# Router of an attention-plus-experts block: top four by max and max_index, tile sums on TensorE, table first, LayerNorm statistics moved

## The edit

The router's top four is taken from raw logits with `max` (eight largest of a row) and `max_index`, tile by tile, before the last own tile is copied out; the softmax is then an exponential of 32 differences a row, not of 256 values. One 1,024-wide comparison makes the four one-hot tables in bf16. The running sum over tiles moves from VectorE to TensorE, as eight more matmuls in `pe_ranks`. The block count is a shift instead of eight comparisons. The work for the indices of the second expert of a pair (`widx`) and the weights `w4` leaves `route_places` and comes after the table, as `route_weights`. LayerNorm statistics of tiles 13, 14 and 15 move from ScalarE to VectorE, behind the table; tile 11 moves to ScalarE; half of the copies out of tiles 13 to 15 move to VectorE. On GpSimd the attention weights wait for tile 8 instead of tile 6, piece 3 comes behind the first gather, and piece 4 behind the second gather. `run_tensor`, the order of TensorE's instructions, stays.

In the diff below, code of `route_places` that only moved is cut; the old bodies of `route_top4` and `route_places` are in the listing above.

```diff
 
 
     def ln_evac_act(i, half):
-        return i >= NT or (half == 1 and i % 2 == 1)
-
-
-    ACT_STATS = (10, 12, 13, 14, 15)
+        if i < NT:
+            return half == 1 and i % 2 == 1
+        return i < 13 or half == 1
+
+
+    ACT_STATS = (10, 11, 12)
 
     def ln_mean_count(i):
         return sum(1 for j in range(i + 1) if j not in ACT_STATS)
 
 
     def tmp_of(i):
-        return i if i < NTMP else (1, 2, 3, 0, 2, 3, 0, 2, 3)[i - NTMP]
+        return i if i < NTMP else (1, 2, 3, 0, 1, 2, 3, 2, 3)[i - NTMP]
 
...
+    def logits(tb):
+        return PA[2][:, 288:320] if tb == NT - 1 else PA[3][:, tb * 32:(tb + 1) * 32]
+
     def pe_logits(tensor, tb):
         if tb == 0:
             tensor.wait_ge(gate_in, 16)
         pe_x_ready(tensor, tb)
         for k in range(KD):
-            mm = tensor.matmul(out=PA[3][:, tb * 32:(tb + 1) * 32], lhsT=xcols(k, tb * P, P),
+            mm = tensor.matmul(out=logits(tb), lhsT=xcols(k, tb * P, P),
                                rhs=gateb[:, k * 32:(k + 1) * 32],
                                start=(k == 0), stop=(k == KD - 1))
-        if tb == NT - 1:
+        if tb >= NT - 2:
             mm.then_inc(rt_pe, 1)
+
 
     def pe_ranks(tensor):
         tensor.wait_ge(rt_m, 1)
-        tensor.matmul(out=PA[2][:, 0:256], lhsT=trib[:], rhs=r_m[:], start=True, stop=False)
-        tensor.matmul(out=PA[2][:, 0:256], lhsT=onesb2d[:], rhs=r_mc[:, 0:256], start=False, stop=True)
-        tensor.matmul(out=PA[2][:, 256:288], lhsT=onesb2d[:], rhs=r_mc[:, 256:288],
-                      start=True, stop=True).then_inc(rk_pe, 1)
+        tensor.matmul(out=PA[2][:, 0:288], lhsT=trib[:], rhs=r_m[:], start=True, stop=False,
+                      skip_group_check=True)
+        for n in range(1, 9):
+            mm = tensor.matmul(out=PA[2][:, 32 * n:288], lhsT=onesb2d[:], rhs=r_m[:, 0:288 - 32 * n],
+                               start=False, stop=(n == 8), skip_group_check=True)
+        mm.then_inc(rk_pe, 1)
 
...
-            if i == NT:
+            if i == NT + 1:
                 scalar.wait_ge(rt_sub, 1)
-                scalar.activation(out=r_w[:], in_=r_w[:], func=AF.Exp).then_inc(rt_ex, 1)
+                scalar.activation(out=r_m4[:], in_=r_m4[:], func=AF.Exp).then_inc(rt_ex, 1)
...
                 if (u, v) == (0, 0):
-                    scalar.wait_ge(rt_tab, 1)
+                    scalar.wait_ge(rt_wx, 1)
                 act_q(scalar, u, v)
...
+    def route_pick(vector, tb):
+        if tb == 0:
+            vector.wait_ge(rt_pe, 1)
+        if tb == NT - 1:
+            vector.wait_ge(rt_pe, 2)
+        top = r_v8[:, tb * 8:(tb + 1) * 8]
+        vector.max(out=top, in_=logits(tb))
+        vector.drain()
+        vector.max_index(out=r_i8[:, tb * 8:(tb + 1) * 8], in_max=top, in_values=logits(tb))
+
+
     def route_top4(vector):
+        vector.wait_ge(rt_in, 32)
+        vector.drain()
+        e4 = r_e4[:].rearrange("p (a j) -> p a j", j=4)
+        vector.tensor_copy(out=e4, in_=r_i8[:].rearrange("p (a j) -> p a j", j=8)[:, :, 0:4])
+        top = r_v8[:].rearrange("p (a j) -> p a j", j=8)
+        vector.tensor_tensor(out=r_m4[:].rearrange("p (a j) -> p a j", j=4), in0=top[:, :, 0:4],
+                             in1=top[:, :, 0:1].to_broadcast([P, 8, 4]), op=ALU.subtract).then_inc(rt_sub, 1)
+        vector.memset(r_m[:, 256:288], 0.0)
+        vector.drain()
+        s4832 = [P, 4, 8, 32]
+        vector.tensor_tensor(out=r_oh[:].rearrange("p (j a e) -> p j a e", j=4, a=8),
+                             in0=rtc[:, 0:32].unsqueeze(1).unsqueeze(1).to_broadcast(s4832),
+                             in1=r_e4[:].rearrange("p (a j) -> p j a", j=4).unsqueeze(3).to_broadcast(s4832),
+                             op=ALU.is_equal)
+        vector.drain()
+        vector.tensor_tensor(out=r_m2[:], in0=r_oh[:, 0:512], in1=r_oh[:, 512:1024], op=ALU.add)
+        vector.drain()
+        vector.tensor_tensor(out=r_m[:, 0:256], in0=r_m2[:, 0:256], in1=r_m2[:, 256:512],
+                             op=ALU.add).then_inc(rt_m, 1)
+
+    def route_places(vector):
         s832 = [P, 8, 32]
-        iota = rtc[:, 0:32]
-        vector.wait_ge(rt_pe, 1)
-        vector.wait_ge(rt_in, 32)
-        lg = PA[3][:, 0:256].rearrange("p (a b) -> p a b", b=32)
-        vector.tensor_reduce(out=r_mx[:], in_=lg, axis=AX.X, op=ALU.max)
-        vector.drain()
-        vector.tensor_tensor(out=v3(r_w), in0=lg, in1=inner(r_mx[:], s832), op=ALU.subtract).then_inc(rt_sub, 1)
+
+        vector.wait_ge(rk_pe, 1)
+        vector.tensor_scalar(out=r_ni[0][:], in0=PA[2][:, 256:288], scalar1=127.0, scalar2=None, op0=ALU.add)
+        vector.drain()
+        vector.tensor_scalar(out=r_ni[1][:], in0=r_ni[0][:], scalar1=7, scalar2=None, op0=ALU.logical_shift_right)
+        vector.drain()
+        vector.tensor_copy(out=r_nb[:], in_=r_ni[1][:])
+        vector.drain()
+        vector.tensor_scalar(out=r_fl[:, 0:32], in0=r_nb[:], scalar1=1.0, scalar2=None, op0=ALU.is_le)
+        vector.tensor_scalar(out=r_fl[:, 32:64], in0=r_nb[:], scalar1=-2.0, scalar2=0.0, op0=ALU.add, op1=ALU.max)
+        vector.drain()
+        for n in range(5):
+            st = 1 << n
+            src = (r_fl if n == 0 else r_sc[n % 2])[:].rearrange("p (a b) -> p a b", b=32)
+            dst = r_sc[1 - n % 2][:].rearrange("p (a b) -> p a b", b=32)
+            vector.tensor_copy(out=dst[:, :, 0:st], in_=src[:, :, 0:st])
+            vector.tensor_tensor(out=dst[:, :, st:32], in0=src[:, :, st:32], in1=src[:, :, 0:32 - st], op=ALU.add)
+            vector.drain()
+        fc, lc = r_sc[1][:, 0:32], r_sc[1][:, 32:64]
+        vector.tensor_tensor(out=r_lx[:], in0=lc, in1=r_fl[:, 32:64], op=ALU.subtract)
+        vector.tensor_tensor(out=r_fx[:], in0=fc, in1=r_fl[:, 0:32], op=ALU.subtract)
+        vector.drain()
+
+        s3232 = [P, 32, 32]
+        big = r_big[:].rearrange("p (a b) -> p a b", b=32)
+        vector.scalar_tensor_tensor(out=v3(r_v), in0=outer(r_lx[:], s832), scalar=2048.0,
+                                    in1=PA[2][:, 0:256].rearrange("p (a b) -> p a b", b=32),
+                                    op0=ALU.mult, op1=ALU.add)
+        vector.drain()
+        vector.tensor_tensor(out=r_big[:].rearrange("p (j x) -> p j x", j=4), in0=outer(r_v[:], [P, 4, 256]),
+                             in1=r_oh[:].rearrange("p (j x) -> p j x", j=4), op=ALU.mult)
+        vector.drain()
+        vector.tensor_reduce(out=r_v4[:].rearrange("p (a j) -> p j a", j=4),
+                             in_=r_big[:].rearrange("p (j a e) -> p j a e", j=4, a=8), axis=AX.X, op=ALU.add)
+        vector.drain()
+        vector.tensor_copy(out=r_i[0][:], in_=r_v4[:])
...
+    def route_weights(vector):
+        m4 = r_m4[:].rearrange("p (a j) -> p a j", j=4)
         vector.wait_ge(rt_ex, 1)
...
+            last = vector.tensor_scalar(out=widx[:, i * 33 + 32:i * 33 + 33], in0=rtc[:, 33:34],
+                                        scalar1=float(i * P), scalar2=None, op0=ALU.add)
+        last.then_inc(rt_wx, 1)
 
...
@@ -1119,12 +1120,21 @@
                 dve_ln_evac(vector, i - 2)
         dve_stats(vector, 8)
         dve_ln_evac(vector, NT - 2)
+        for tb in range(NT - 1):
+            route_pick(vector, tb)
         dve_ln_evac(vector, NT - 1)
+        route_pick(vector, NT - 1)
+        route_top4(vector)
         dve_stats(vector, 9)
-        route_top4(vector)
-        dve_stats(vector, 11)
         route_places(vector)
         route_table(vector)
+        dve_stats(vector, 13)
+        dve_stats(vector, 14)
+        dve_ln_evac(vector, 13)
+        dve_stats(vector, 15)
+        dve_ln_evac(vector, 14)
+        route_weights(vector)
+        dve_ln_evac(vector, 15)
         q, late, sums = 0, None, 0
         for kind, u, v in SCHED[LEAD:]:
             if late is not None:
@@ -1229,7 +1239,7 @@
         for rows in (TOWN, 4 * TOWN, NE * NPC * P):
             bound[rows] = gpsimd.to_reg(rows - 1)
         gpsimd.dma_start(out=gateb[:], in_=gate_d[:]).then_inc(gate_in, 16)
-        gpsimd.wait_ge(x_in[XBUF[6]], x_count(6))
+        gpsimd.wait_ge(x_in[XBUF[8]], x_count(8))
         load_w(gpsimd, 0)
         load_w(gpsimd, 1)
 
@@ -1242,16 +1252,14 @@
         for i in range(4, 7):
             gpsimd.wait_ge(xs_st[i], xs_count(i))
         load_piece(gpsimd, 2)
-        gpsimd.wait_ge(ln_out, 12)
-        load_piece(gpsimd, 3)
         for i in range(NT):
             gpsimd.wait_ge(xs_st[tmp_of(i)], xs_count(i))
-        bank, n = MU["LN", 13, 1]
+        bank, n = MU["LN", 10, 1]
         gpsimd.wait_ge(m_full[bank], n + 1)
         gpsimd.wait_ge(rt_tab, 1)
         gather_x(gpsimd, 0)
-        gpsimd.wait_ge(ln_out, 13)
-        load_piece(gpsimd, 4)
+        gpsimd.wait_ge(ln_out, 12)
+        load_piece(gpsimd, 3)
         for half in range(2):
             bank, n = MU["LN", NTS - 1, half]
             gpsimd.wait_ge(m_full[bank], n + 1)
@@ -1281,6 +1289,9 @@
                 if u + 1 < NB:
```

(79 more changed lines are left out.)

## The computation

```python
xn = layernorm(x)                      # x: (4, 2048, 2048) f32
# attention, 16 heads of 128: rotary, rms-norm of q and k, causal softmax
attn = out_proj(softmax(mask(q @ k.T * scale)) @ v)
# router and experts: 32 experts, top 4, hidden 2048, inner 768
logits = xn @ gate                     # (tokens, 32)
w = softmax(logits, axis=-1)
w4, i4 = top_k(w, 4)
w4 = w4 / w4.sum(axis=-1, keepdims=True)
ffn = sum over the four experts e = i4 of w4 * (silu(xn @ Wg[e]) * (xn @ Wu[e])) @ Wd[e]
out = x + attn + ffn
```

## The kernel as it stood

| | |
|---|---|
| time before, median of 3 runs | 2486.62 us (2481.32, 2486.62, 2529.0) |
| the profiled execution: its own time, its span | 2500.57 us, 2499.0 us |
| busy share of the span | PE 84%, PEld 48%, DVE 38%, ACT 40%, POOL 22% |
| chain that ended last, by engine | PE 55%, DMA 26%, DVE 7%, ACT 5%, issue 4% |
| DMA queue q0 (the software queue, GpSimd's) | 386.20 MB, 88.7% of the 16 engines' span |
| DMA share, 90 to 115, 115 to 145, 145 to 180, 180 to 300 us | 1.01, 0.76, 0.82, 1.02 |

### Its profile

The page is one execution under the profiler, slowest core; times in us unless marked ns, Lnnn a source line. Parts: engine busy times, 40 slices in busy tenths (PEclk is TensorE's granted clock), DMA queues, the critical chain, the costliest instruction groups (busy, mean ns, idle before and its releaser), DMA issues.

```text
span 2499.0 us, 39724 instructions; the slowest of 8 cores (2462.0 to 2499.0 us)
## 1 busy us (share of the span) xinstructions
PE 2097.9 (84%) x12721; PEld 1205.0 (48%) x12899; DVE 940.9 (38%) x2005; ACT 993.4 (40%) x1967; POOL 545.6 (22%) x645
## 2 busy tenths in 40 slices
PE   3479789988798989889898989897998899887692
PEld 3345445644464447444654456443644464444330
DVE  6724342334224332434242423342243324342178
ACT  5834444344425443445344433443253424453000
POOL 0022212222222222222222222222222212222100
PEclk9689989999999999999999999998999999999896
DMA  9989999999999999999999999999999999999998
GB/s 279 199 153 177 175 177 174 175 180 170 175 177 171 177 177 178 167 177 172 183 165 177 179 180 175 164 176 176 174 155 182 169 177 170 180 171 214 260 261 352
DMA packets 107351, 466.63 MB, mean 187 GB/s; under 512 B 49680, under 2 KB 52368, under 8 KB 77456
## 3 DMA queue, kind: packets, MB, share of 16 engines
q0 software_dynamic: 92304, 386.20, 88.7%
q1 hardware_dynamic: 10112, 64.00, 7.9%
q10 hardware_dynamic: 4736, 13.88, 1.4%
HBM read 1371.56 MB, written 82.31 MB: 582 GB/s over the span
## 4 chain that ended last, share of the span: by engine, by line
PE 55%; DMA 26%; DVE 7%; ACT 5%; issue 4%; DVEq 2%; ACTq 1%; POOL 0%; SPq 0%; POOLq 0%
PE PM L563 19%; DMA ring<-wall 19%; PE PA L485 11%; PE PM L585 10%; PE PA L453 8%; DMA y4b<-y_scr 3%; DMA resid<-x_tiles 2%; DMA xstage<-x_tiles 2%; DVE resid L1110 2%; PE PM L542 1%; PE PA L531 1%; ACT sl L696 1%; PE PA L518 1%; PE PA L503 1%; PE PA L505 1%
## 5 line engine op out<-in xcount | busy, mean ns | idle before, releaser
L563 PE MATMUL PM<-ring,xT 128*128 128x384 bf16 x4096 | 727.5, 333 | 76.0 <-DMA ring<-wall 61.7
L563 PEld LDWEIGHTS PM<-ring,xT 128*128 128x128 bf16 x4096 | 402.5, 99 | 357.7 <-issue 105.3
L585 PE MATMUL PM<-ring,hT 128*128 128x512 bf16 x1466 | 379.5, 410 | 74.2 <-DVE hT L1172 28.5
L1194 POOL DMA_INDIRECT ring<-wall,widx x192 | 196.7, 1024 | 787.3 <-PE PM L563 399.2
L485 PE MATMUL PA<-xnT,wring 128*128 128x512 bf16 x1506 | 343.9, 379 | 1.9 <-ACT q_sb L665 0.3
L694 ACT ACTIVATE sl<-gs 128x192 f32<-128x192 f32 x256 | 92.9, 363 | 595.4 <-DVE gs L1076 580.8
L585 PEld LDWEIGHTS PM<-ring,hT 128*128 128x128 bf16 x1536 | 155.1, 104 | 260.8 <-issue 122.0
L1076 DVE TENSOR_SCALAR gs<-PM 128x192 f32<-128x192 f32 x256 | 91.2, 356 | 447.0 <-PE PM L563 441.4
L1083 DVE TENSOR_TENSOR gs<-gs,sl 128x192 f32<-128x192 f32 x256 | 91.7, 358 | 418.9 <-ACT sl L698 388.2
L1189 POOL DMA_DIRECT2D ring<-wall x190 | 107.6, 566 | 624.7 <-PE PM L585 293.8
L453 PE MATMUL PA<-wring,xnT 128*128 128x256 bf16 x2048 | 238.5, 276 | 4.8 <-DMA wring<-watt 4.8
(11 more groups left out here) (150 smaller groups left out, 1944.4 us busy)
## 6 DMA issues: line engine op xcount, KB each, us to landing
ring<-wall POOLq DMA_DIRECT2D x190, 1536.0 KB
y4b<-y_scr SPq DMA_DIRECT2D x16, 2048.0 KB, 20.6
wring<-watt POOLq DMA_DIRECT2D x56, 512.0 KB
xstage<-x_tiles SPq DMA_DIRECT2D x16, 1024.0 KB, 25.8
resid<-x_tiles SPq DMA_DIRECT2D x1, 8192.0 KB, 48.0
out<-resid ACTq DMA_DIRECT2D x16, 512.0 KB, 15.4
xn_scr<-xn_tmp ACTq DMA_DIRECT2D x8, 512.0 KB, 20.7
wend<-watt POOLq DMA_DIRECT2D x8, 512.0 KB, 34.5
```

The lines of the kernel that those rows point to most:

```text
L563: mm = tensor.matmul(out=PM[bank][:, 0:384], lhsT=xT[b % 2][:, k * P:(k + 1) * P], rhs=buf[:, k * 384:(k + 1) * 384], start=(k == 0), stop ...
L585: mm = tensor.matmul(out=PM[bank][:], lhsT=hT[:, j * P:(j + 1) * P], rhs=buf[:, j * 1024 + c * 512: j * 1024 + (c + 1) * 512], start=(j == ...
L1194: gpsimd.indirect_dma_start(out=ring[n % NR][:], out_offset=None, in_=wall_d[:], in_offset=bass.IndirectOffsetOnAxis(ap=widx[:, i * 33 + e ...
```

## A guess before measuring

The prediction took the start of the expert weight stream (DMA share 1.02) to set the end; 3 us at the first expert block plus perhaps 2 from the second gather gave 3 to 5, 2486.6 less 4.6: 2482 us, between 2468 and 2494.

## Timing with the edit

Change in run time: +0.58%.

The changed kernel takes 2497.28 us (median of nine runs, 2492.21 to 2537.03); the kernel before, run beside it, takes 2486.34 us. The ratio is 1.0058, 95% interval 1.0043 to 1.0073: slower by about 0.6%, 14 us. The forecast was 2482 us.

A forecast was written before the change was run, and what follows sets the result against it.

The forecast's parts named there:

- the end follows the start of the weight stream: Whole kernel: its end follows the first load that waits for a used buffer, at 151.32 us before the change.
- The cost of the router: VectorE's router: top four falls from 17.6 us to about 4, places lose about 8; alone, table 20 to 25 us earlier.
- TensorE's order would swallow most of it: Table's matmuls stay behind LayerNorm tile 12, put at 94 to 96 us; table ends about 107, some 9 us left.
- the 3 us that it gave the first expert block: First expert block: tile 15's copies end at 125.5 us, against 128.5 before, a gain of 3 us.
- the second gather would be quicker without piece 4 ahead of it: GpSimd's queue: the second gather no longer queues behind piece 4, perhaps 2 us more gain.
- The way to the other side that the prediction named: Tile 12 or table after 110 us, tiles 13 to 15 after 128.5, piece 4 delays first down projection: 5 us, 2492.
- the statistics of tiles 13 to 15, behind the table, give most of the gain back: On VectorE they wait for the table, 3 us each, 107 to 119 us; most of some 9 us goes back.
- the forecast gain of 4.6 us: Whole kernel: terms sum to 3 to 5 us; 2486.6 less 4.6 gives 2482 us.

## Looking back

### Why the prediction was wrong

The kernel became slower, 1.0058 (1.0043 to 1.0073), because two weight loads were moved, the V weights and piece 4; the router and the statistics, left as changed, cost nothing at the end that the runs resolve. The V weights of the attention wait for tile 8 of x instead of tile 6 and land so late that TensorE stands 13.4 us (4.8 before) in front of the transposes of LayerNorm tile 8; all of ScalarE's later tiles, the router's table and the first expert block shift with them. With this wait alone put back, the first weight load for a used ring buffer, which starts the steady weight stream, goes out at 153.5 us instead of 161.1, and the ratio falls to 1.0019 (1.0001 to 1.0037). Piece 4 of the expert weights, moved behind the second gather, lies in GpSimd's queue ahead of the conditional reload of ring buffer 0, and TensorE waits 5.7 us for that reload. With only the pieces put back that load goes out at 155.0 us (ratio 1.0027, 1.0002 to 1.0052). With both put back it goes out at 147.5 us and the kernel takes 0.9989 (0.9966 to 1.0012) of the time before: the slowdown is gone, with the router and the statistics still as changed.

Point by point:

- **That the end follows the start of the weight stream: borne out, uneven in size.** The prediction took the first weight load for a used ring buffer, here called the reuse load, for the landmark. The first expert transposes are the poorer one: they ranged from 119.4 to 134.1 us in four kernels whose reuse load went out between 146.9 and 151.3 us and whose ratios, 0.9986 to 1.0007, can't be told apart. These intervals overlap, so no finer order is shown. In the whole change the load is 9.8 us late and the time 14 us longer, with an interval of about 11 to 18 us. The 1 to 8 us beyond the opening were not traced; they stay open.
- **The cost of the router: about right.** The top four was put at about 4 us, partly hidden in waits for x. It took 6.1 us in all, 3 of them behind the last logits, against 17.6 before; the places were to lose 8 us and went from 20 to 12.2.
- **That TensorE's order would swallow most of it: right in mechanism, wrong in time, and this is the step that failed.** Tile 12 was put at 94 to 96 us. It ended at 103.4 (101.29 plus 2.09), because the sum held no term for the V weights, although the diff moves their wait and the profile before already shows TensorE waiting 4.8 us for them. So the table came at 116.2 us, not 107, and the first expert transposes at 135.6, not 125.5. With the V weights put back ScalarE ends tile 12 at 96.5, and the same two are at 109.3 and 128.8: the rest of this sum was short by 2 to 3 us, which uses up the 3 us that it gave the first expert block.
- **That the second gather would be quicker without piece 4 ahead of it, 2 us of gain: wrong, the second term that failed.** The second block's transposes do start 11.1 us after the first's, against 14.7 before, but with the two pieces put back it is 10.8. What goes with the shorter time in the traces is that the gather is issued 20 us behind the last weight piece, not 12.7. The late expert block alone does that: with only the V weights made late in the kernel before, piece 4 stays ahead, and the second block starts 10.3 us after the first. And piece 4 was not free behind the gather: with the pieces put back the reuse load goes out 6.1 us earlier.
- **The way to the other side that the prediction named, and left out of its sum: in the main what happened.** It had the table later than 110 us (116.2), the tiles behind it ending after 128.5 (last copy of tile 15 at 135.2) and piece 4 late, for about 5 us and 2492 us; measured were 14 us and 2497 us. It named no cause for a late tile 12, and the load that piece 4 held up was the reload of buffer 0, not the first down projection, before which TensorE waits only 2.86 us, for VectorE.
- **That the statistics of tiles 13 to 15, behind the table, give most of the gain back: right at the first expert transposes (6.5 us), nothing at the reuse load.** They were put at 12 us and took 11.2 (116.28 to 127.50). With them and those of tile 11 put back as well, the transposes start at 123.7 instead of 130.3 us and the load goes out at 148.2 instead of 147.5; the ratios are 0.9986 and 0.9989.

With both loads put back the forecast gain of 4.6 us is neither shown nor excluded: the interval 0.9966 to 1.0012 reaches from 8 us faster to 3 us slower.

Where the router's 20 us went (11.5 of the top four, 8 of the places) has two layers. The first is TensorE's program order, in which the table stands behind tile 12: with the table's matmuls ahead of that tile (and both loads put back) the table ended at 97.6 instead of 110.8 us. The second is GpSimd's DMA queue: in that kernel the first gather was issued at 98.6 us and TensorE waited for it until 119.4, the second was issued at 122.1 and waited for until 137.8, and the reuse load went out at 146.9, 0.6 us earlier. The ratio was 1.0002 (0.9975 to 1.0028). Four expert pieces of 1.5 MB lie ahead of that first gather in the same queue (three issued from 69.3 us, one at 86.6). From 69.3 to 98.6 us the queue moved 3.7 MB, as the loads of x took 26% of the engines' time, so some 2.5 MB were left when the gather was issued. The queue moves about 174 GB/s when it has the engines to itself (386 MB in 88.7% of 2499 us). By this estimate the 2.5 MB and the gather's own 0.5 MB take 17 us, to about 116; the gather landed at 119.2. The Trainium skill, page "DMA: Bandwidth & Descriptors", section "Two DMAs through the same engine are not ordered", states that within one queue of one DMA engine descriptors start in order. The trace agrees with that: the gather lands 20.6 us after its issue. No run took the pieces away from in front of the gathers, so that the queue is what sets this last floor is read from the traces and not shown by an experiment. The granted clock adds to what is open here: from 180 to 300 us it was 0.81 in this trace, against 1.00 in that of the kernel before.

### What to carry to other kernels

Cost every wait that a diff moves, loads first, and not only the work that it is named after: here one changed tile number in a wait put the weight stream off by 7.6 us, while some 20 us of VectorE work taken out of the router's path gave no gain that the runs resolve. On an engine with one program order, ask for each load that comes later which unrelated instructions stand behind its first user. When a shorter chain opens onto a queue that already holds megabytes, look at when the small transfer lands, not when it is issued, and check what a load moved out of one transfer's way is now in front of.

### What the runs showed of the hardware that was not expected

On 128 rows of 32 f32 values in PSUM the eight largest took 0.18 to 0.20 us, and their indices 0.09 us for loading the values and 0.19 us for the search, about 0.44 us a tile with the gaps between them. Before, one round of the top four on 8 tiles at once took six instructions of 0.42 us, 3.0 us in all.

The nine matmuls that replaced the running sums on VectorE took 0.95 us of TensorE (0.29 and 0.66, granted clock 1.00). The three that stood in their place took 1.02 us (0.37, 0.42 and 0.23, granted clock 0.50), after eight additions on VectorE of 1.9 us in all.

The time from the issue of a gather on GpSimd to the start of its user varied nearly threefold: 7.4 us (132.89 to 140.28) with both loads put back, where TensorE did not even wait for it and the last weight piece had been issued 20 us earlier, and 20.8 us (98.61 to 119.42) with the table ahead of tile 12, where some 2.5 MB of pieces lay ahead in the queue and TensorE did wait.
